# A drain that carries TensorE's end-of-series signal in a gather, Gram and MLP kernel

### Which function is being tuned?

```python
h = relu(dense @ dw1 + db1)
dense_emb = relu(h @ dw2 + db2)
sparse_emb = emb_tables[f_ids, sparse_idx]               # 2048 x 26 x 64
emb = concatenate([dense_emb[:, None, :], sparse_emb], axis=1)
inter = einsum('bfd,bgd->bfg', emb, emb)
pairs = inter[:, iu0, iu1]                               # 351 pairs
z = concatenate([emb.reshape(B, -1), pairs], axis=1)
z = relu(z @ ow1 + ob1)
z = relu(z @ ow2 + ob2)
z = relu(z @ ow3 + ob3)
return z @ ow4 + ob4
```

### What was edited?

Every `then_inc` that stood on the last matmul or transpose of a series moves to a `nc.tensor.drain()` issued right behind it. This holds for the transposes of tiles 0 to 14 and the first two groups of tile 15, the turned pairs, both Gram halves, the pairs' part of layer 1, the turned hidden layer and all upper stages. The rest of tile 15's own code and the dense network keep their signals on the matmuls. Nothing else is changed.

```diff
@@ transposes(t, n)
                 for k in range(a, b):
-                    last = nc.tensor.transpose(tr_ps[:, n % 2, (k - a) * P:(k - a + 1) * P], pair_of(t, k),
-                                               ident_sb[:])
-                last.then_inc(transposed, 1)
+                    nc.tensor.transpose(tr_ps[:, n % 2, (k - a) * P:(k - a + 1) * P], pair_of(t, k), ident_sb[:])
+                nc.tensor.drain().then_inc(transposed, 1)
@@ turn_pairs
-                mm.then_inc(pairs_turned, 1)
+                nc.tensor.drain().then_inc(pairs_turned, 1)
@@ gram(t, half)
-                mm.then_inc(gram_done, 1)
+                nc.tensor.drain().then_inc(gram_done, 1)
@@ pairs1(t)
-                mm.then_inc(l1_done, 1)
+                nc.tensor.drain().then_inc(l1_done, 1)
@@ turn_hidden1(t)
-                mm.then_inc(h1_turned, 1)
+                nc.tensor.drain().then_inc(h1_turned, 1)
@@ upper(b, s, evacuated)
-                    mm.then_inc(l2_done, 1)
+                    nc.tensor.drain().then_inc(l2_done, 1)
...
-                    mm.then_inc(l3_done, 1)
+                    nc.tensor.drain().then_inc(l3_done, 1)
...
-                    nc.tensor.matmul(upper_ps(b, s)[0:1, 0:n], w4_sb[:], h3[:, 0:n], start=True, stop=True).then_inc(l4_done, 1)
+                    nc.tensor.matmul(upper_ps(b, s)[0:1, 0:n], w4_sb[:], h3[:, 0:n], start=True, stop=True)
+                    nc.tensor.drain().then_inc(l4_done, 1)
```

More of the change, by code:

```diff
@@ L720, in turn_pairs @@
                 for c in range(PC):
-                    mm = nc.tensor.transpose(tr_ps[0:PR, 0, c * P:(c + 1) * P],
-                                             pairs_b[t % 2][:, c * PR:(c + 1) * PR], ident_sb[:])
-                mm.then_inc(pairs_turned, 1)
+                    nc.tensor.transpose(tr_ps[0:PR, 0, c * P:(c + 1) * P],
+                                        pairs_b[t % 2][:, c * PR:(c + 1) * PR], ident_sb[:])
+                nc.tensor.drain().then_inc(pairs_turned, 1)
             def gram(t, half):
@@ L737, in gram @@
                         bank, r = 2 * h + j // SETS % 2, j % SETS
-                        mm = nc.tensor.matmul(gram_ps[:, bank, r * GCOLS:(r + 1) * GCOLS],
+                        nc.tensor.matmul(gram_ps[:, bank, r * GCOLS:(r + 1) * GCOLS],
                                               x.rearrange("p c f -> p (c f)"), x[:, :, 0:SLOTS],
                                               start=True, stop=True)
-                mm.then_inc(gram_done, 1)
+                nc.tensor.drain().then_inc(gram_done, 1)
             def features1(t, a, b):
@@ L766, in pairs1 @@
                 for c in range(PC):
-                    mm = nc.tensor.matmul(l1_ps[t % 2][:], pairs[t % 2][:, c, :], w1p_sb[:, c, :],
-                                          start=False, stop=c == PC - 1)
-                mm.then_inc(l1_done, 1)
+                    nc.tensor.matmul(l1_ps[t % 2][:], pairs[t % 2][:, c, :], w1p_sb[:, c, :],
+                                     start=False, stop=c == PC - 1)
+                nc.tensor.drain().then_inc(l1_done, 1)
             def turn_hidden1(t):
@@ L773, in turn_hidden1 @@
                 for m in range(M1):
-                    mm = nc.tensor.transpose(l1_ps[t % 2][:, m * P:(m + 1) * P], h1[t % 2][:, m * P:(m + 1) * P],
-                                             ident_sb[:])
-                mm.then_inc(h1_turned, 1)
+                    nc.tensor.transpose(l1_ps[t % 2][:, m * P:(m + 1) * P], h1[t % 2][:, m * P:(m + 1) * P],
+                                        ident_sb[:])
+                nc.tensor.drain().then_inc(h1_turned, 1)
             def upper(b, s, evacuated):
@@ L790, in upper @@
                     for k in range(M1):
-                        mm = nc.tensor.matmul(upper_ps(b, s)[:, 0:n], w2_sb[:, k, s * P:(s + 1) * P], h1t[b % 2][:, k, 0:n],
-                                              start=(k == 0), stop=(k == M1 - 1))
-                    mm.then_inc(l2_done, 1)
+                        nc.tensor.matmul(upper_ps(b, s)[:, 0:n], w2_sb[:, k, s * P:(s + 1) * P], h1t[b % 2][:, k, 0:n],
+                                         start=(k == 0), stop=(k == M1 - 1))
+                    nc.tensor.drain().then_inc(l2_done, 1)
                 elif s == 2:
                     for k in range(M2):
-                        mm = nc.tensor.matmul(upper_ps(b, s)[:, 0:n], w3_sb[:, k, :], h2[:, k, 0:n],
-                                              start=(k == 0), stop=(k == M2 - 1))
-                    mm.then_inc(l3_done, 1)
-                else:
-                    nc.tensor.matmul(upper_ps(b, s)[0:1, 0:n], w4_sb[:], h3[:, 0:n], start=True, stop=True).then_inc(l4_done, 1)
+                        nc.tensor.matmul(upper_ps(b, s)[:, 0:n], w3_sb[:, k, :], h2[:, k, 0:n],
+                                         start=(k == 0), stop=(k == M2 - 1))
+                    nc.tensor.drain().then_inc(l3_done, 1)
+                else:
+                    nc.tensor.matmul(upper_ps(b, s)[0:1, 0:n], w4_sb[:], h3[:, 0:n], start=True, stop=True)
+                    nc.tensor.drain().then_inc(l4_done, 1)
             def last_gram():
```

### Where does the old version spend its time?

One profiled execution on the slowest core, in us unless ns is written; L12 is line 12 of the kernel. 1 busy time (PEld: TensorE's weight loads), 2 busy tenths in 40 slices (PEclk: granted clock), 3 DMA queues, 4 the chain that ended last, 5 costly groups with the idle time before them and its releaser, 6 DMA issues.

```text
span 531.5 us, 8426 instructions
## 1 busy us (share of the span) xinstructions
PE 444.0 (84%) x2262; PEld 236.4 (44%) x2262; DVE 155.7 (29%) x299; ACT 148.7 (28%) x334; POOL 384.4 (72%) x410
## 2 busy tenths in 40 slices
PE   5948968776895979879696997988879799998898
PEld 1315425342442535344352543535344354535686
DVE  2311403332150323403332141332313232341343
ACT  2403313231231323114240231323132131413422
POOL 5777777777777777777777777777777777777730
PEclk9987979899796999979898897998997799999999
DMA  8321121111111111111111111111111111111100
GB/s 268 112 43 29 26 80 30 26 30 29 26 29 28 29 28 28 29 29 27 29 30 26 28 30 27 30 26 30 28 26 27 27 27 27 28 25 28 27 17 3
DMA packets 19429, 19.56 MB, mean 37 GB/s; under 512 B 9760, under 2 KB 10787, under 8 KB 19369
## 3 DMA queue, kind: packets, MB, share of 16 engines
q0 software_dynamic: 12992, 13.33, 10.8%
q1 hardware_dynamic: 5202, 5.26, 3.1%
q10 hardware_dynamic: 1188, 0.44, 0.4%
HBM read 18.99 MB, written 0.01 MB: 36 GB/s over the span
## 4 chain that ended last, share of the span: by engine, by line
POOL 51%; PE 24%; issue 20%; DMA 3%; DVE 1%; ACT 1%; POOLq 0%
POOL emb L304 50%; PE l_ps L759 8%; PE gram_ps L738 3%; DMA emb<-table_dram,rows 3%; PE l_ps L767 2%; PE tr_ps L791 2%; PE l_ps L853 1%; PE gram_ps L853 1%; POOL own L304 1%; PE tr_ps L700 1%; PE gram_ps L791 1%; PE l_ps L774 0%; PE l_ps L750 0%; ACT h L540 0%; DVE pairs L364 0%
## 5 line engine op out<-in xcount | busy, mean ns | idle before, releaser
L304 POOL DMA_INDIRECT emb<-table_dram,rows x396 | 374.7, 946 | 123.9 <-issue 118.0
L759 PE MATMUL l_ps<-w_sb,feat 128*128 128x512 f32 x390 | 201.0, 665 | 2.2 <-ACT feat L503 1.3
L759 PEld LDWEIGHTS l_ps<-w_sb,feat 128*128 128x128 f32 x390 | 79.6, 214 | 104.6 <-issue 98.7
L700 PE MATMUL tr_ps<-ident_sb,emb 128*128 128x128 f32 x194 | 35.4, 306 | 55.9 <-DMA emb<-table_dram,rows 54.9
L383 DVE COPY gram_c<-gram_ps 32x432 f32<-32x432 f32 x60 | 36.5, 609 | 147.9 <-PE gram_ps L738 147.5
L738 PEld LDWEIGHTS gram_ps<-slots 64*128 64x128 f32 x960 | 57.9, 193 | 15.6 <-issue 13.0
L738 PE MATMUL gram_ps<-slots 64*128 64x108 f32 x960 | 63.3, 284 | 1.3 <-DVE gram_c L383 1.3
L700 PEld LDWEIGHTS tr_ps<-ident_sb,emb 128*128 128x128 f32 x194 | 25.0, 154 | 86.6 <-issue 74.0
L523 ACT COPY gram_c<-gram_ps 32x432 f32<-32x432 f32 x60 | 30.5, 508 | 105.6 <-PE gram_ps L738 105.0
L350 DVE COPY feat<-tr_ps 128x512 f32<-128x512 f32 (+2 forms) x33 | 16.1, 489 | 149.3 <-PE tr_ps L700 146.4
L503 ACT COPY feat<-tr_ps 128x512 f32<-128x512 f32 (+1 forms) x32 | 18.4, 576 | 131.1 <-PE tr_ps L700 130.3
(11 more groups left out here) (112 smaller groups left out, 213.4 us busy)
## 6 DMA issues: line engine op xcount, KB each, us to landing
own<-table_dram SPq DMA_DIRECT2D x896, 0.2 KB
emb<-table_dram,rows POOLq DMA_INDIRECT x396, 2.5
own<-table_dram ACTq DMA_DIRECT2D x384, 0.2 KB
w_sb<-ow_dram SPq DMA_DIRECT2D x3, 1024.0 KB, 9.1
w1p_sb<-ow_pairs_dram SPq DMA_DIRECT2D x1, 708.0 KB
w_sb<-ow_dram SPq DMA_DIRECT2D x1, 512.0 KB
w_sb<-ow_dram SPq DMA_DIRECT2D x1, 256.0 KB, 11.8
idx_raw<-idx_dram ACTq DMA_DIRECT2D x1, 208.0 KB, 6.4
```

The lines of the kernel that those rows point to most:

```text
L304: pool.indirect_dma_start(out=pair_of(t, c // 2)[:, c % 2 * D:(c % 2 + 1) * D], out_offset=None, in_=table, in_offset=bass.IndirectOffsetO ...
L700: last = nc.tensor.transpose(tr_ps[:, n % 2, (k - a) * P:(k - a + 1) * P], pair_of(t, k), ident_sb[:])
L759: nc.tensor.matmul(l1_ps[t % 2][:], feat[t % 2][:, n - 1, :], w1_sb[:, n - 1, :], start=False, stop=False)
```

### How long did it take before?

| what | value |
|---|---|
| median of three runs | 533.56 us |
| profiled execution, its own time | 533.44 us |
| its span in the trace | 531.5 us |
| mean granted TensorE clock | 0.926 of full speed |
| TensorE (PE) busy | 444.0 us, 84% |
| GpSimd (POOL) busy | 384.4 us, 72% |
| VectorE (DVE), ScalarE (ACT) busy | 155.7 us, 148.7 us |
| 396 gathers, mean of one | 946 ns |
| chain that ended last | POOL 51%, PE 24%, issue 20%, DMA 3% |

### What did the forecast say?

GpSimd's gathers pace the kernel up to about 417 us, then TensorE alone. 31 x 0.17 = 5.3 us plus about 0.3 us for six drains: 533.56 + 5.6 = 539.2 us, range 535.3 to 543.5.

### What happened to the run time?

Slower: a run takes 1.3% more time than it did.

The changed kernel takes 540.52 us (median of 6 runs, 538.91 to 540.77) against 533.51 us (6 runs, 532.69 to 534.07): 7.0 us slower, ratio 1.0126 with a 95% interval of 1.0111 to 1.0141. The profiled execution took 539.23 us, its span is 537.2 us.

A forecast was written before the change was run, and what follows sets the result against it.

The forecast's parts named there:

- the middle: Tiles before about 417 us, paced by GpSimd's gathers: about ten drains per tile, 1.7 us, under waits of 4.80 and 3.36 us, cost nothing.
- the tail: From the transposes at 419.59 us to the end, TensorE sets the pace: 37 drains, 31 of them at 0.17 us, 5.3 us.
- lost overlap: At each drain the next series can no longer start under the previous one's tail: 0.07 us or more, seen at Gram to layer 3.
- slower start: Behind each drain the series starts on an idle array: four matmuls take 0.71 us behind a wait, 0.61 in a stream.
- 31 exposed drains: Drains of the tail not straight ahead of a wait for another engine: 0.17 us each, 5.3 us together.
- later signal: The signal given by the drain comes later than from the matmul; about 0.3 us for six drains, a cost no row prices.
- six hidden drains: Tail drains straight ahead of a wait for another engine (turned pairs, transposes before the hidden layer's): only a later signal, about 0.3 us.
- The drain itself: At each drain, a little on top of the 0.17 us for the drain and its later signal, which no row prices.
- a drain that holds up nothing: Counter-case: signals come when the last matmul's result lands, overlap stays, 533.6 us; chance of landing within 0.2%: 0.08.

### Why was the prediction right, and which of its terms were off?

The main cause: each drain delays the start of the next series by 0.2 to 0.4 us unless TensorE or the path behind it waits there anyway, and 38 of them stand in the last 118 us, where TensorE, and no longer the gathers, sets the pace. With all drains in place and the signals back on the matmuls the kernel took 540.68 us, as much as the changed one (540.52 us), and the stretch from the last wait for a gather to the last tile's single transpose grew from 96.38 to 102.50 us, by 6.1 us. In the profile of the changed kernel it grew by 4.8 us, and by 5.9 us when tile 12's features, which happened to run at a higher clock, are left out. The rest of the 7.0 us, some 0.9 us, is TensorE standing still inside the last Gram, at a place that moves with the number of instructions ahead of it.

- Where the drains cost. The prediction said that the middle absorbs them and the tail, from about 417 us, pays in full. So it was. With drains in tiles 0 to 11 alone, 112 of them, the kernel took 534.08 us against 533.05 us, and the profile has the excess behind the last drain, in the last Gram. With drains from tile 12 on alone, 45 of them, it took 540.74 us, and the tail grew by 6.0 us apart from tile 12's features. In the middle the waits for gathers shrank from 4.80 to 2.01 us and from 3.36 to 0.80 us and hid everything. The margin in the tail is small: in one profile in which tile 12's features ran 1.6 us faster, TensorE waited 0.48 us for a gather again at tile 14.

- What a drain costs. The prediction took a lost overlap of 0.07 us and a slower start of 0.10 us, 0.17 us for each of 31 exposed drains, and nearly nothing for six. The measured mean is 0.16 us over all 38 drains of the tail (the prediction counted 37), so the product came out (5.6 us forecast, 6.1 us measured), but by luck, through two terms that were both off. The slower start was misread: in the kernel before, four such matmuls take 0.71 us also where TensorE has not waited, as here, straight behind the turned hidden layer (timeline of TensorE, 405 us to the end):

```profile
505.48 0.71 PE L853 MATMUL l_ps<-feat,w_sb 128*128 128x128 f32 x4
```

  Four transposes behind a drain take 0.63 to 0.65 us, where they took 0.60 us in the stream. What a drain costs is in the start of the next series. One turn of the loop, tile 13, at full clock in both profiles, takes 28.92 us before and 30.62 us after, with 11 drains, which give:

| from the start of one series to the start of the next | before | after | drain's cost |
|---|---|---|---|
| transposes to Gram | 0.53 | 0.74 | 0.21 |
| Gram to turned pairs (through VectorE and ScalarE) | 6.64 | 6.71 | 0.07 |
| turned pairs to pairs' layer 1 (through VectorE) | 1.16 | 1.16 | 0 |
| pairs' layer 1 to turned hidden layer (2 drains) | 3.53 | 3.78 | 0.25 |
| turned hidden layer to features | 0.53 | 0.73 | 0.20 |
| upper layer 2 to transposes | 3.44 | 3.83 | 0.39 |
| one group of transposes to the next | 1.05 | 0.96 | -0.09 |
| transposes to features | 0.22 | 0.38 | 0.16 |
| Gram to layer 3 | 1.97 | 2.28 | 0.31 |
| layer 3 to transposes | 1.82 | 2.03 | 0.21 |

  The two stretches of features, 3.54 and 4.49 us, end in no drain and changed by 0.01 us or less. An exposed drain costs 0.16 to 0.39 us, more than forecast; and more drains than forecast hide. Behind the first Gram of a turn the features start 0.33 us later (2.84 us after the Gram's start before, 3.17 us now), but 0.26 us of it only takes the place of a wait of the turned pairs for VectorE and ScalarE, and 0.07 us is left.

- Lost overlap or later signal. The prediction charged the six hidden drains for a later signal. There is next to none: VectorE started 0.04 us after the modelled end of a Gram before and 0.06 us after it now, and moving the signals back changed the time from 540.52 to 540.68 us. The Trainium skill, "TensorE: Matmul & The Clock Gate", Step-by-step, says that the draining of one matmul through the array overlaps the filling by the next. The trace agrees: the next series started 0.07 us before the modelled end of a Gram, and 0.24 us after it once a drain stood between.

- The drain itself. The prediction allowed only a little for it and named the lost overlap as the price. With two drains behind each series the kernel took 544.04 us: a second drain, behind which there is no overlap left to lose, still costs 0.10 us. So the price of the first may hold the passage of the instruction as well as the overlap; how it splits stays open, since the two need not add up.

- What the prediction missed is the term for shifted code, which it did not have. TensorE stands still for 0.85 us in the last Gram, 68 matmuls before its end. The runs place it at a bound between blocks of 256 instructions. With 157 drains put into tiles 1 to 11, where TensorE waits anyway, the gap stood at the same matmul as with the change and the kernel took 534.33 us (ratio 1.0022); with 256 drains there the gap left the Gram and the kernel took 533.37 us (ratio 0.9998). A matmul of the trace comes with its weight load, so it counts two instructions. From 11 matmuls behind the Gram with a shift of 0 or 256, the bound moves forward by half the shift: 45 / 2 gives 12 before the end, 112 / 2 gives 45, 157 / 2 gives 68, and 314 / 2, less the 128 of a whole block, gives 18. The traces of the kernels with these numbers of drains ahead have gaps at 12, 45, 68 and 18. Before the change the gap was there too (four matmuls took 0.96 us where four took 0.61), but in a place where TensorE would otherwise wait for the picked pairs: from the features behind the Gram to the turned pairs it is 1.88 us in both profiles. Now it stands ahead of VectorE's turning of the Gram, which everything waits for. From the last tile's single transpose to the last matmul 13.27 us became 14.22 us.

- The sum was 533.56 + 5.6 = 539.2 us; the runs give about 533.5 + 6.1 + 0.9 = 540.5 us. The way in which it could have ended on the other side, a drain that holds up nothing, is refuted by the later start of every exposed series.

### What carries over to other kernels?

Keep the end-of-series signal on the last matmul: a signal from a drain reached the consumers no sooner here, and each drain at which TensorE did not wait anyway cost 0.2 to 0.4 us. Count such costs only behind the last wait for another engine's pace, and there take each boundary by itself, since some lead through another engine and cost next to nothing (here 0 and 0.07 us). An edit that adds instructions anywhere ahead of a stretch of very short matmuls can move a stall of half a microsecond or more in or out of it; before an effect of 0.2% is put down to the edit, shift the code by dummy instructions where the engine idles and see whether it stays.

### What did the runs show of the hardware?

- At a block bound TensorE stood idle for 0.48 to 1.50 us inside the last Gram, whose 128 matmuls of 27 columns, as many as a block of 256 instructions holds with their weight loads, take 1.28 us. In the changed kernel the DMA view, here from 520 to 526 us in 40 slices of 0.15 us, has one instruction block (0.02 MB) moved in the slice from 522.70 us:

```profile
GB/s 0 0 0 0 0 0 0 0 0 0 3 0 0 0 55 0 0 0 109 0 0 0 0 0 0 0 0 0 0 0 0 0 0 0 0 0 0 0 0 0
...
q8 instruction: 1, 0.02, 1.2%
```

  TensorE goes on at 525.26 us, 2.6 us after it. That this is the block it waits for is inferred from the two times. The Trainium skill, "Runtime: NRT & Kernel Launch", Instruction fetch mechanics, says that the instructions are refilled in blocks of 16 KiB, 256 instructions, which the places of the gaps in the traces bear out, and that crossing a bound is mostly hidden. Here no series of longer matmuls from 405 us to the last Gram shows a gap inside, but the last Gram does, and the measured gaps decide.

- The record of an instruction can be far shorter than its cost: the second of two drains is recorded with 13 ns and moves the next series by 0.10 us.
